# Sums of conv2 taps moved from VectorE and GpSimd to TensorE in the prologue of a graph network kernel

**Profile.** One profiled execution on the slowest core, in us unless ns is written; L12 is line 12 of the kernel. 1 busy time (PEld: TensorE's weight loads), 2 busy tenths in 40 slices (PEclk: granted clock), 3 DMA queues, 4 the chain that ended last, 5 costly groups with the idle time before them and its releaser, 6 DMA issues.

```text
span 446.8 us, 7944 instructions
## 1 busy us (share of the span) xinstructions
PE 419.8 (94%) x2648; PEld 354.6 (79%) x2648; DVE 356.8 (80%) x891; ACT 258.0 (58%) x526; POOL 156.3 (35%) x141
## 2 busy tenths in 40 slices
PE   8776989999999999999999999999999999999990
PEld 6665968899878988799878988799878988789570
DVE  2597867899868986899878987799878987799644
ACT  3346852757656673656646673666747673664533
POOL 2540015324622165323623165323713155321122
PEclk9896999999999999999999999999999999999997
DMA  7950090204810084203910074203920071000101
GB/s 260 370 195 23 11 384 7 73 0 151 290 57 23 1 289 160 72 1 132 310 51 23 0 292 154 70 0 111 313 69 24 0 276 52 0 0 1 47 1 48
DMA packets 37285, 48.52 MB, mean 109 GB/s; under 512 B 1552, under 2 KB 18576, under 8 KB 37136
## 3 DMA queue, kind: packets, MB, share of 16 engines
q1 hardware_dynamic: 37264, 48.25, 31.4%
HBM read 44.05 MB, written 4.19 MB: 108 GB/s over the span
## 4 chain that ended last, share of the span: by engine, by line
PE 81%; DVE 5%; ACT 4%; DMA 4%; issue 3%; POOL 1%; DVEq 0%; POOLq 0%; ACTq 0%
PE ps L312 16%; PE ps L313 16%; PE ps L314 16%; PE ps L329 11%; PE ps L420 10%; DMA adjN<-in_adjN 4%; PE ps L361 3%; PE ps L320 2%; ACT adjN L541 2%; PE ps L341 2%; PE ps L371 2%; PE ps L456 1%; PE ps L413 1%; POOL rstd L1113 1%; DVE stats L747 1%
## 5 line engine op out<-in xcount | busy, mean ns | idle before, releaser
L312 PE MATMUL ps<-sig_h,w2h 128*128 128x256 f32 x320 | 92.8, 290 | 1.0 <-issue 1.0
L313 PE MATMUL ps<-sig_l,w2h 128*128 128x256 f32 x320 | 90.8, 284 | 0.0
L314 PE MATMUL ps<-sig_h,w2l 128*128 128x256 f32 x320 | 90.7, 283 | 0.0
L1113 POOL TENSOR_TENSOR rstd<-rstd,neg_half 128x4 f32<-128x4 f32 x32 | 47.5, 1483 | 91.6 <-DVE rstd L753 91.6
L312 PEld LDWEIGHTS ps<-sig_h,w2h 128*128 128x128 f32 x320 | 60.6, 190 | 3.7 <-issue 3.4
L329 PEld LDWEIGHTS ps<-yd,adjT 128*128 128x128 f32 x512 | 58.3, 192 | 6.1 <-issue 3.5
L329 PE MATMUL ps<-yd,adjT 128*128 128x128 f32 x512 | 58.8, 275 | 2.3 <-DVE yd L763 2.3
L313 PEld LDWEIGHTS ps<-sig_l,w2h 128*128 128x128 f32 x320 | 60.4, 189 | 0.3
L314 PEld LDWEIGHTS ps<-sig_h,w2l 128*128 128x128 f32 x320 | 60.4, 189 | 0.0
L420 PE MATMUL ps<-em,msg 128*128 128x512 f32 x128 | 57.4, 592 | 0.0
L528 ACT ACTIVATE xN<-xN,shift,rstd 128x128 f32<-128x128 f32 x64 | 26.3, 483 | 52.3 <-DVE shift L758 52.3
(11 more groups left out here) (132 smaller groups left out, 936.8 us busy)
## 6 DMA issues: line engine op xcount, KB each, us to landing
adjT<-in_adjT SPq DMA_DIRECT2D x16, 1024.0 KB, 7.4
adjN<-in_adjN SPq DMA_DIRECT2D x15, 1024.0 KB, 5.6
xT<-in_xT SPq DMA_DIRECT2D x16, 256.0 KB, 5.7
xN<-in_xN SPq DMA_DIRECT2D x16, 256.0 KB, 2.8
out<-mixed SPq DMA_DIRECT2D x16, 256.0 KB, 2.4
em<-in_w2T SPq DMA_DIRECT2D x1, 1088.0 KB, 10.8
adjN<-in_adjN SPq DMA_DIRECT2D x2, 512.0 KB, 3.8
gate_tiles<-in_staged SPq DMA_DIRECT2D x1, 576.0 KB, 12.1
```

Source lines behind the costliest of these rows:

```text
L312: nc.tensor.matmul(o, wh, parts[0], start=start, stop=False)
L313: nc.tensor.matmul(o, wh, parts[1], start=False, stop=False)
L314: return nc.tensor.matmul(o, wl, parts[0], start=False, stop=stop)
L1113: nc.gpsimd.tensor_tensor(out_, src, neg_half[:, 0:out_.shape[1]], ALU.pow).then_inc(done, 1)
```

**Starting point.**

| what | value |
|---|---|
| median of 3 runs (lowest to highest) | 448.39 us (447.88 to 449.67) |
| the profiled execution, its time and its span | 448.64 us, 446.8 us |
| granted TensorE clock, mean | 0.981 |
| TensorE busy | 419.8 us, 94% of the span |
| VectorE busy | 356.8 us, 80% |
| ScalarE busy | 258.0 us, 58% |
| GpSimd busy | 156.3 us, 35% |
| chain that ended last, share of TensorE | 81% |
| gather products, 128x512 float32, two instructions each | 57.4 us for 64 products |

**Task.**

```python
adj_hat = adj + eye; d = sum(adj_hat, -1) ** -0.5
x = layernorm(x + relu(((d * adj_hat * d) @ x) @ W.T + b))
h = relu(bn1(conv1d(x.T, conv1_w)))
h = bn2(conv1d(h, conv2_w, pad=8))             # 17 taps
x_conv = relu(h + x.T).T
s = x @ w_se.T + b_se
A = exp(-(sq_n + sq_m - 2 * s @ s.T))
x_nmp = (A * adj) @ relu(x @ w_msg.T + b_msg)   # the mask is adj
x = layernorm(x + gru([x_conv, x_nmp], x))    # gates by w_ih, w_hh
```

**Modification.** The sums B2, B1, B3 and A2 are now made by TensorE: the identity as the stationary operand, the taps as the moving ones, four or two products of 512 columns that add up in one bank of PSUM, from where ScalarE and VectorE read them. C2 stays an addition, on GpSimd. VectorE's two functions of sums and GpSimd's two are gone. Of the spare products, the nine at the start stay, the six behind `first_layer_in(0, 1)` now run ahead of it, and the five before the second transposes are gone. The weights are taken in another order, with the last tap and conv1's weight first, then the single taps. The first conv2 part writes another bank in pair 0, and no longer waits for the messages. The lists of all four engines are redrawn.

```diff
+        SUMMED = {"B2": (0, (0, 1, 2, 3)), "B1": (2, (0, 2)), "B3": (3, (1, 3)), "A2": (1, (0, 1))}
...
+        TAP_ORDER = ("A1", "A3", "C1", "C3", "C2", "B2", "B1", "B3", "A2")
+        X1_WEIGHTS, CONV2_WEIGHTS, GATE_WEIGHTS = 2, 2 + len(ORDER), len(weight_halves)
...
+            def tap_sum(k, start=0, stop=None):
+                pe.wait_ge(taps_in, 16)
+                at, taps = SUMMED[k]
+                for i, r in list(enumerate(taps))[start:stop]:
+                    mm = nc.tensor.matmul(bank(at), ident, w2[:, r:r + PHASES * GT - 3:PHASES, :], start=i == 0, stop=i == len(taps) - 1)
+                if i == len(taps) - 1:
+                    mm.then_inc(sum_mm, 1)
...
-                if part == 0:
+                if part == 0 and not first:
                     pe.wait_ge(mb_ok, of_pair(pair, 3, 4))
                 if first:
-                    pe.wait_ge(w_hi, 2 + sum(len(x) for x in PARTS[:part + 1]))
-                    pe.wait_ge(w_lo, 2 + sum(len(x) for x in PARTS[:part + 1]))
+                    need = up_to("B2") if part == 0 else CONV2_WEIGHTS
+                    pe.wait_ge(w_hi, need)
+                    pe.wait_ge(w_lo, need)
...
             first_layer_adj(0, 0)
+            spare_products(6)
             first_layer_in(0, 1)
-            spare_products(6)
+            tap_sum("B2", 0, 2)
             transpose_x1(0, 0)
             first_layer_adj(0, 1)
+            tap_sum("B2", 2)
...
             messages(0, 0, 0)
-            spare_products(5)
+            tap_sum("B1")
+            tap_sum("B3")
             transpose_x1(0, 1)
+            tap_sum("A2")
             conv1(0, 0, 1, True)
             messages(0, 0, 1)
...
# ScalarE
             degree(0, 1)
+            x1_norm(0, 0)
             act.wait_ge(taps_in, 16)
             weights_hi(0, 1)
-            x1_norm(0, 0)
+            act.wait_ge(w1_in, 16)
+            weights_hi(1, X1_WEIGHTS)
+            weights_hi(X1_WEIGHTS, up_to("A1"))
             x1_out(0, 0, 0, False)
-            act.wait_ge(taps_step, 3)
-            weights_hi(1, 2)
-            act.wait_ge(w1_in, 16)
-            weights_hi(2, 3)
-            act.wait_ge(near_taps, 1)
-            weights_hi(3, 4)
-            act.wait_ge(near_taps, 2)
-            weights_hi(4, 5)
+            weights_hi(up_to("A1"), up_to("C3"))
+            act.wait_ge(c2_ok, 1)
+            weights_hi(up_to("C3"), up_to("C2"))
+            act.wait_ge(sum_mm, 1)
+            weights_hi(up_to("C2"), up_to("B2"))
             act.wait_ge(fold_ok, 1)
             act.wait_ge(halo_ok, 2)
             conv1_out(0, 0, True)
             b2_hi(0, 0, True)
-            weights_hi(5, 7)
+            near_hi(0, 0, True)
             x1_norm(0, 1)
-            near_hi(0, 0, True)
+            far_hi(0, 0, True)
+            act.wait_ge(sum_mm, 2)
+            weights_hi(up_to("B2"), up_to("B1"))
             x1_out(0, 0, 1, False)
-            far_hi(0, 0, True)
-            weights_hi(7, 8)
+            act.wait_ge(sum_mm, 3)
+            weights_hi(up_to("B1"), up_to("B3"))
+            act.wait_ge(sum_mm, 4)
+            weights_hi(up_to("B3"), up_to("A2"))
             conv1_out(0, 1, True)
             b2_hi(0, 1, True)
+            mixed_hi(0, 0, True)
             near_hi(0, 1, True)
-            mixed_hi(0, 0, True)
-            weights_hi(8, 10)
             far_hi(0, 1, True)
-            weights_hi(10, CONV2_WEIGHTS)
             mixed_hi(0, 1, True)
...
# VectorE
-            tap_sums_odd()
-            tap_sums_whole()
-            weights_lo(0, 1)
+            weights_lo(0, X1_WEIGHTS)
+            weights_lo(X1_WEIGHTS, up_to("A1"))
             x1_lo(0, 0, 0)
-            weights_lo(1, 4)
+            weights_lo(up_to("A1"), up_to("C2"))
             first_layer_out(0, 1)
             first_layer_sum(0, 1)
             first_layer_norm(0, 1)
+            weights_lo(up_to("C2"), up_to("B2"))
+            first_shift(0, 1)
             far_signals(0, 0)
-            first_shift(0, 1)
             b2_lo(0, 0)
             message_out(0, 0, True)
-            weights_lo(4, 7)
             mixed_signals(0, 0, True)
             near_lo(0, 0)
+            far_lo(0, 0)
+            weights_lo(up_to("B2"), up_to("B1"))
             x1_lo(0, 0, 1)
-            far_lo(0, 0)
-            weights_lo(7, 8)
+            weights_lo(up_to("B1"), up_to("A2"))
             b2_lo(0, 1)
             message_out(0, 1, True)
             dist_rows(0, True)
             near_lo(0, 1)
+            mixed_lo(0, 0)
             far_signals(0, 1)
-            mixed_lo(0, 0)
+            far_lo(0, 1)
             mixed_signals(0, 1, True)
-            far_lo(0, 1)
-            weights_lo(8, CONV2_WEIGHTS)
             mixed_lo(0, 1)
...
# GpSimd
-            near_tap_b1()
+            tap_sum_c2()
             first_layer_own(0, 1, True)
-            near_tap_b3()
```

More of the change, by code:

```diff
@@ L157, in tap_tiles @@
             return v[:, at * D:(at + n) * D].rearrange("p (k o) -> p k o", o=D)
-        w2, w2_a2, w2_b2 = tap_tiles(early, 0, TAPS), tap_tiles(early, TAPS, GT), tap_tiles(early, TAPS + GT, GT)
+        w2 = tap_tiles(early, 0, TAPS)
         early = gate_tiles[:].rearrange("p a s n -> p (a s n)")
-        w2_b1, w2_b3 = (tap_tiles(early, GT * i, GT) for i in range(2))
         w2_c2 = tap_tiles(early, 10, GT)
@@ L179, in gnn_kernel @@
         b0_in, bias_in = sem("b0_in"), sem("bias_in")
-        taps_step, near_taps, w_hi, w_lo = sem("taps_step"), sem("near_taps"), sem("w_hi"), sem("w_lo")
+        sum_mm, c2_ok, w_hi, w_lo = sem("sum_mm"), sem("c2_ok"), sem("w_hi"), sem("w_lo")
         fold_ok, fold_step = sem("fold_ok"), sem("fold_step")
@@ L208, in gnn_kernel, with summed @@
         mv1_ok, var1_ok, rstd1_ok, shift1_ok, out_ok = (sem(x) for x in "mv1_ok var1_ok rstd1_ok shift1_ok out_ok".split())
-        whole_taps = dict(B2=(w2_b2, 1.0), B1=(w2_b1, 1.0), B3=(w2_b3, -1.0), A2=(w2_a2, 1.0), C2=(w2_c2, -1.0),
-                          A1=(w2[:, 0:TAPS - 1:PHASES, :], 1.0), A3=(w2[:, 1:TAPS:PHASES, :], -1.0),
+        def summed(k):
+            return bank(SUMMED[k][0]).rearrange("p (k o) -> p k o", o=D)
+        whole_taps = dict(B2=(summed("B2"), 1.0), B1=(summed("B1"), 1.0), B3=(summed("B3"), -1.0), A2=(summed("A2"), 1.0),
+                          C2=(w2_c2, -1.0), A1=(w2[:, 0:TAPS - 1:PHASES, :], 1.0), A3=(w2[:, 1:TAPS:PHASES, :], -1.0),
                           C1=(w2[:, 2:TAPS:PHASES, :], -1.0), C3=(w2[:, 3:TAPS:PHASES, :], 1.0))
@@ L219, in tap_halves, with up_to, b2_bank @@
             return ((tap_range(w2h, k), tap_range(w2l, k)), *whole_taps[k])
-        weight_halves = [((w2h[:, LAST_TAP:, :], w2l[:, LAST_TAP:, :]), w2[:, TAPS - 1:, :], 1.0), tap_halves("B2"),
-                         ((w1h[:], w1l[:]), w1, 1.0)] + [tap_halves(k) for k in ORDER[1:]] + [
+        TAP_ORDER = ("A1", "A3", "C1", "C3", "C2", "B2", "B1", "B3", "A2")
+        weight_halves = [((w2h[:, LAST_TAP:, :], w2l[:, LAST_TAP:, :]), w2[:, TAPS - 1:, :], 1.0),
+                         ((w1h[:], w1l[:]), w1, 1.0)] + [tap_halves(k) for k in TAP_ORDER] + [
             ((wihh[:], wihl[:]), wih, 1.0), ((whhh[:], whhl[:]), whh, 1.0)]
-        X1_WEIGHTS, CONV2_WEIGHTS, GATE_WEIGHTS = 3, 2 + len(ORDER), len(weight_halves)
+        X1_WEIGHTS, CONV2_WEIGHTS, GATE_WEIGHTS = 2, 2 + len(ORDER), len(weight_halves)
+        def up_to(k):
+            return X1_WEIGHTS + TAP_ORDER.index(k) + 1
         PARTS = (("B2",), ("B1", "B3"), ("A2", "C2"), ("A1", "A3"), ("C1", "C3"))
         PART_BANK = (7, 1, 3, 1, 3)
+        FIRST_B2_BANK = 0
+        def b2_bank(first):
+            return bank(FIRST_B2_BANK if first else PART_BANK[0])
         block = ctx.enter_context(nc.Block())
@@ L392, in conv2 @@
                 for half, k in enumerate(PARTS[part]):
-                    o = bank(PART_BANK[part])[:, half * 2 * PT:(half + 1) * 2 * PT].rearrange("p (s t) -> p s t", s=2)
+                    o = (b2_bank(first) if part == 0 else bank(PART_BANK[part]))[:, half * 2 * PT:(half + 1) * 2 * PT].rearrange("p (s t) -> p s t", s=2)
                     signal = ORDER.index(k)
@@ L592, in b2_copy @@
                     act.wait_ge(y1_ok, after(pair - 1, 0))
-                nc.scalar.activation(b2_out, bank(PART_BANK[0])[:, 0:2 * PT].rearrange("p (s t) -> p s t", s=2), ACT.Identity,
+                nc.scalar.activation(b2_out, b2_bank(first)[:, 0:2 * PT].rearrange("p (s t) -> p s t", s=2), ACT.Identity,
                                      bias=bn_fac[:, 3:4], scale=bn_fac[:, 2:3]).then_inc(b2_out_ok, 1)
@@ L890, in combine_far @@
             def combine_far(pair, first):
-                if first:
-                    dve.wait_ge(w_lo, 5)
-                else:
+                if not first:
                     dve.wait_ge(y1_ok, after(pair - 1, 0))
@@ L1037, in small_weights_folded @@
                 nc.vector.tensor_tensor(fac[:, 1, :], bn4[:, 1, :], bn_tmp[:, 2:4], ALU.subtract).then_inc(fold_ok, 1)
```

(6 more changed lines are left out.)

**After the run.** Run time stayed within half a per cent, down by 0.44%.

The changed kernel takes 448.51 us (median of 20 executions, 447.16 to 450.4). Beside it the kernel before was run 20 times too, and its median is now 450.74 us (447.88 to 452.9) instead of the 448.39 us of three runs. The ratio is 0.9956, 95% interval 0.9938 to 0.9975: faster by 0.44%, or 2.0 us, with an interval of 1.1 to 2.8 us. The forecast of 2.0 us less was the measured one, but it had been set against a base that lay 2.35 us too low, and 448.51 us lies just above its range.

The account below looks back on a forecast made before the run. The pair loop keeps TensorE busy almost without a gap, so the prologue, through VectorE's chain of waits, can only shift its start. Gains of 0.3 + 0.3 + 1.0 + 0.4 = 2.0 us off 448.39 give 446.4 us, range 444.8 to 448.5.

Parts of the forecast that it names:

- forecast of 2.0 us less: Whole kernel: gains of 0.3, 0.3, 1.0 and 0.4 us in the prologue, taken off 448.39 us.
- Graph 1's first-layer output 1.1 us earlier: Prologue: about 4 us of sums leave VectorE, so this output comes about 27.1 us instead of 28.24.
- Only 0.3 us of it left at the normalisation: Graph 1's normalisation, now behind the near signal's high half, starts about 33.0 us instead of 33.31.
- 0.3 us since x1 of graph 1 has fewer things ahead on VectorE: Prologue, after the normalisation: x1 of graph 1 has less ahead of it on VectorE, 0.3 us more won.
- 1.0 us by the clock: Graph 1's conv1 and message products take about 2.3 us instead of 3.3 if the clock is held.
- 0.4 us by the dropped wait for the messages and the weight order: Ahead of the first conv2 part: no wait for messages, and later weight halves no longer ahead, some 0.4 us.
- Conv2's start 2.06 us earlier: End of the prologue's chain: conv2 starts about 40.3 us instead of 42.36.
- All behind it should move by the same amount: Exponentials, next adjacency load (5.37 us from 53.66) and degree sums follow conv2's start and move equally.
- The way to the other side: Tap products wait, holding up transposes and second adjacency products; later ones delay graph 1's conv1: 1.5 us lost, 449.9 us.

Follow-up runs that it names:

- run 20: No follow-up run, but words of "was run 20 times too": the unchanged kernel before, executed 20 times beside the changed one, median 450.74 us (447.88 to 452.9).
- Both edits together: Kernel before with twelve spare products instead of five and VectorE's three additions of taps left out (halves of single taps instead): 447.31 us against 449.94, ratio 0.9916.
- The relief alone: Kernel before with VectorE's three additions of taps left out, halves taken of single taps, and ScalarE's wait for the sums gone: 448.95 us against 450.49, ratio 0.9945.

**Why the forecast of 2.0 us less met the size by luck and missed the level.**

Starts are counted here from the start of the second graph's scaled products, which both kernels reach by the same load, degree sums and reciprocal root, in one profiled execution of each kernel. The second graph of the first pair is graph 1.

**The cause.** The kernel became 0.44% faster (ratio 0.9956, interval 0.9938 to 0.9975) since conv2 of the first pair starts earlier, by 2.43 us in the traces, and that has three sources. The largest is TensorE's clock: its granted clock from 34 to 42 us went from 0.57 to 1.00, because the sums fill most of the pause of 3.2 us ahead of the second graph's transposes (1.5 us are left). Filling that pause with products of zeros, all else as before, gave a ratio of 0.9962 (0.9933 to 0.9991) by itself and started conv2 1.34 us sooner behind the normalisation; taking the last six sum products out of the changed kernel put the clock back to 0.51 there and the ratio to 0.999 (0.9958 to 1.0022). The mean granted clock of all timed executions points the same way: its median is 0.981 before (0.978 in the second set of runs), 0.990 changed, 0.980 without the last six sum products, 0.985 with the added products of zeros only. It also holds an earlier stretch, at half clock from 17.2 to 20.6 us before and at the upper level in the changed kernel, which is not on the chain of waits of the kernel before.

The second source is that conv2 no longer waits for the message additions: it started 1.17 us behind graph 1's low half before and 0.10 us behind it now. From the normalisation to conv2 the changed kernel takes 6.83 us, where the old one with its pause filled takes 7.71, so this wait and the new order are worth 0.88 us; at half clock in both they are worth 1.09 us (9.05 before, 7.96 changed without the last six sum products). They were not changed alone.

The third source is VectorE's relief of three additions. By itself, in the old lists, it measured as much as the clock within the intervals (ratio 0.9945, 0.9921 to 0.997). Both edits together gave 0.9916 (0.9883 to 0.9948), which fits two gains that add but does not exclude that they share a part. Only 0.21 us of the relief reached the second graph's normalisation in the changed kernel. Two steps of the new lists took about 1 us each back in the traces, one ahead of the normalisation and one behind conv2's start, where the distance products now wait for ScalarE; the two were not put back together.

The Trainium skill, in "TensorE: Matmul & The Clock Gate", section "HAM oscillation — how this bites in real kernels", says that waits between bursts of matmuls let the clock gate close again, so that the next burst runs slowly. The trace of the kernel before agrees: 0.57 behind the pause of 3.2 us.

**The base: the step that failed.** The prediction took 2.0 us from the three-run median of 448.39 us and gave 446.4, range 444.8 to 448.5. The kernel before had a median of 450.74 us over 20 executions, and the changed kernel's 448.51 us lay just above the range; 0.9956 of 448.39 would have been 446.4 us. Single executions of one kernel differ by up to 5 us (447.88 to 452.9). Over the profiled executions of all kernels run, the start of graph 1's scaled products alone lay between 19.5 and 21.3 us: between 19.5 and 20.2 with the landing of the adjacency, and at 21.1 to 21.3 in three, of old and new lists, where the first graph's first-layer products had taken 5.4 us instead of 3.8, part of them at half clock. A range for the time, not for the difference, has to hold that spread of the base too, and this one had not.

**Graph 1's first-layer output 1.1 us earlier:** right; 1.04 us from the scaled products. That so little of the 4 us taken from VectorE is left has two reasons: more weight halves stand ahead of the output now (seven instead of four), and VectorE and GpSimd still collide. The low half of x1 took 1.55 us instead of 0.68, under a GpSimd addition of 1.71 us, and ended 0.56 us behind it. The Trainium skill, in "GPSIMD Engine Reference", section "1. Specifications", lists the SBUF interfaces as shared with VectorE, with contention where a VectorE instruction has two SBUF inputs; the traces agree, before (1.37 us for a half that takes 0.3 us alone) and after, though a weight half that began together with that GpSimd addition took no longer than alone (0.68 us).

**Only 0.3 us of it left at the normalisation:** right, 0.21 us. ScalarE waited for GpSimd's near signal, made after the reciprocal roots, though the normalisation's shift was ready at 31.45 us. With the normalisation put back ahead, it started 0.96 us earlier and the kernel's ratio was 0.993 (0.9902 to 0.9957).

**0.3 us since x1 of graph 1 has fewer things ahead on VectorE:** nothing. VectorE waited for ScalarE's high half in both kernels (0.29 us before, 0.34 us now), and the low half followed it by 0.03 and 0.04 us.

**1.0 us by the clock:** a little low. Transposes, conv1 and messages of the second graph ran at the upper level; 1.34 us were measured by filling the pause alone. The prediction had left out the transposes, 1.12 us at half clock and 0.66 now.

**0.4 us by the dropped wait for the messages and the weight order:** low; 0.88 to 1.09 us by the two comparisons above.

**Conv2's start 2.06 us earlier:** 3.1 us in the traces, 2.43 from the scaled products, which is 0.21 + 1.34 + 0.88.

**"All behind it should move by the same amount":** wrong, the second step that failed. The first exponential moved by 0.73 of 2.43 us. VectorE's new list makes the far low half before the mixed signals of graph 1; that half waits for ScalarE, and ScalarE's copies for the distance products stand in line behind the mixed high half. TensorE had 1.3 us of new waiting there. With VectorE's old order of the last five steps the wait was 0.4 us, the first exponential came 0.95 us earlier and the ratio was 0.9928 (0.9897 to 0.9959). In the old lists, with products of zeros added, a lead of 1.36 us at conv2 was still 1.39 us at the second pair.

**The size of 2.0 us** was met by luck. Conv2's lead was 0.43 us above the forecast and the loss behind it 1.70 us, so the errors have opposite signs but do not cancel: in the traces 0.6 us is left at the second pair, 1.3 us with the earlier start of that execution, where the 20 executions give 2.0 us (1.1 to 2.8).

**The way to the other side,** TensorE held up by the taps (1.5 us slower), came as a wait but not as a loss. TensorE waited 1.6 us for the taps, which landed at 19.02 us, and the changed kernel's chain of waits runs through them and the first-layer transposes to the low half of x1; VectorE was busy with weight halves until 22.61 us, though, and began that half at 22.65. The ten sum products took 9.3 us, 0.93 us each, close to the estimated 0.9. The transposes behind the first two sum products started at 20.89 us instead of 22.41, where six products of zeros had stood ahead of them, and the second adjacency's products started at 22.00 us, behind their own load, instead of 22.85.

**Open.** How the 2.0 us divide between clock, dropped wait and relief is not settled in the times: the intervals are 1.7 to 2.9 us wide. The relief alone measured 2.5 us (1.4 to 3.6) by the ratio and 1.5 us by the medians, where its trace shows 1.1 us at the normalisation; the difference isn't explained.

**What to carry to other kernels.**

Work moved to an idle TensorE can pay twice, by what it takes off another engine and by the clock that it holds for the products behind it; ask for both, and try products of zeros alone to price the second. A lead won at one point counts only where the in-order lists behind it let it through: follow the first instruction of each engine that then waits. Give the forecast of a time the spread of the base as well as that of the difference.

**What the runs showed of the hardware.**

The half clock outlasted the pause ahead of it by a varying time: in the kernel before it stood from 34.3 to 41.1 us, behind a pause that had begun at 31.80 us, but with products of zeros added and VectorE's sums left out from about 37.3 to 44.1 us, although TensorE was busy without a break from 40 us. A wait of 2.0 us was followed by the fall to half clock there, and by none with the added products of zeros alone. Early in the prologue it was the same: in three of the eight profiled executions, of kernels with the old lists and with the new ones, the clock stood at half from about 11.3 to 14.7 us, and the first graph's first-layer products took 5.4 us instead of 3.8. In one of these the wait ahead of them was 1.87 us, while the changed kernel's execution had a wait of 2.13 us and no fall.

Across executions the mean granted clock ran from 0.977 to 0.993 with the added products of zeros alone and only from 0.985 to 0.993 in the changed kernel. Its sums of A2 also fill the second pause, between the transposes and conv1; that this is the reason isn't shown, as the mean holds the earlier stretches too.
